# Second expert layer as three float32r products, first layer's weights fetched by DMA for each tile

## The chip, the cores and the metric

The kernel runs on one core of a Trainium2 chip. The metric is the device time of one execution in microseconds; lower is better. The core has five engines with a queue of instructions each: TensorE (PE, matrix products; its weight loads are recorded apart as PEld), VectorE (DVE), ScalarE (ACT), GpSimd (POOL) and SyncE (SP, which here only issues DMAs). They wait for each other with semaphores, all written out by hand.

## The reference

A decoder block on 8 sequences of 512 rows with 256 features: self-attention with 16 heads, cross-attention over a context with a bias matrix, and a mixture of 8 experts of which each row uses 2. Each part is followed by a layer norm. What matters here is the last part:

```python
router_logits = jnp.einsum('bth,eh->bte', x, router_w)
topk_values, topk_indices = jax.lax.top_k(router_logits, TOP_K)
topk_weights = jax.nn.softmax(topk_values.astype(jnp.float32), axis=-1).astype(x.dtype)
h1 = jnp.einsum('bth,efh->btef', x, w1) + b1          # w1: 8 x 1024 x 256
h1 = jax.nn.gelu(h1, approximate=False)
expert_outputs = jnp.einsum('btef,ehf->bteh', h1, w2) + b2   # w2: 8 x 256 x 1024
...
mixed_output = jnp.sum(topk_expert_outputs * topk_weights[..., None], axis=2)
...
x = _layernorm(x + _L0_ffn_ref(x, ...), axis=-1)
```

All inputs and the output are float32.

## The kernel before

**Attention part.** The 4096 rows are 32 units of 128 rows. `run` goes through 38 unit steps, n = -3 to 34, and in each step seven stages work on seven different units (`LEADS`: front is unit n+3, peak n+2, row n+1, soft n, attn n-1, cross n-2, route n-3). Each step has 16 slots k, and every engine's code names what it does in which slot; that alone sets the order on an engine's queue. Slots 0, 2, .. 14 have a pair of score products (L790 for the maximum, L795 for the exponentials; float32r on 32 rows of the array). The route stage chooses two experts for each row and scatters rows to `sorted_x` in DRAM, sorted by expert. From step 30 on no peak stage is left, from 32 on no soft stage: what runs then is the end of the pipeline, a chain of small steps for the last units (y1 L1078, z L1151, x1 L893, its transpose, cross scores, router). After it DVE makes a table (L1209): for each of 71 tiles its expert and where its rows start.

**Expert part.** A tile is 128 sorted rows of one expert; `run_tiles` goes through 71 of them. In step t, PE transposes the rows of tile t+1 (L832), does the first layer of tile t (L843: 8 x 2 products with 128x128 weights from `w1f` and 128 columns of rows) and the second layer of tile t-1 (L856: 8 products, hidden values as 128x128 weights, 256 columns of `w2`). ACT does the Gelu in 8 pieces (L986). DVE copies the expert's first-layer weights out of `arena1` to one of two buffers `w1f` (L1221), copies the transposed rows (L1223), and makes the weighted result `yo` (L1239). POOL adds `yo` to `sums` in DRAM with a scatter (L634), each after the one before has landed. SP fetches the rows of a tile three steps ahead (L519).

**Memory.** `arena1` and `arena2` hold 64 KB per partition each. During attention they hold working buffers (`prob` and `halves` fill `arena2`); later `arena1` holds all of w1, `arena2` all of w2, 1 MB per expert. SP loads an expert's part when the buffers under it are free: w1 of experts 5 to 7 in steps 0 to 2, the other 13 in steps 29 to 32 (L472, L476).

**Last layer norm** (`L531` on). The sums come back in 8 groups of 4 rows per partition. Per group DVE does the statistics (L1256 to L1263), POOL the root (L641), DVE two of the four rows (L1270) and ACT the other two (L997), with two buffers for the statistics in turn.

## Time and profile before

| | |
|---|---|
| Median of 3 runs | 1443.72 us (1441.68 to 1443.93) |
| Profiled execution, its own time | 1446.84 us |
| Its span in the profile | 1445.0 us |
| TensorE clock granted, mean | 0.95 of full (2.4 GHz) |
| Busy: PE / PE weight loads / DVE / ACT / POOL | 90% / 63% / 57% / 47% / 29% |
| Moved by DMA | 119.05 MB |

The profile is one execution. Spans are those of a hardware profiler; ends of matrix products are modelled, and a product's record starts with its weight load where that could not be done earlier. A fp32 product has two records, a float32r product one. "Idle before" is the time that an engine stood still just ahead of an instruction, with what ended it. Times of the profiled execution and of the median differ by 3.1 us, 0.2%.

### The profile page before, as it was taken

The numbers are of one execution on the slowest core, as the hardware profiler recorded it, in microseconds if no ns is written. First come the engines' busy times: TensorE is split into PE (matmuls) and PEld (weight loads), VectorE is DVE, ScalarE is ACT, GpSimd is POOL, SyncE is SP. The second block draws the span as 40 slices with busy tenths as digits, with TensorE's granted clock in tenths as the row PEclk, the third lists the DMA queues.
The fourth block names the chain that finished last, engine by engine and source line by source line (L and its number), as shares of the span: only waits on it lengthen the run. The fifth ranks groups of instructions, "written<-read, shape, count | busy, mean of one in ns | idle before, by whom it ended". The sixth has DMA issues, their size and how long they took to land.

```text
span 1445.0 us, 29247 instructions
## 1 busy us (share of the span) xinstructions
PE 1304.2 (90%) x8862; PEld 907.2 (63%) x8863; DVE 829.4 (57%) x2277; ACT 680.2 (47%) x1451; POOL 420.7 (29%) x560
## 2 busy tenths in 40 slices
PE   4789999999999999999998965999999999999990
PEld 1334555555545555555554444999999999999980
DVE  2567887878787878787877334333333333333325
ACT  0056666666666666666666532333333333333322
POOL 3012233333333232323233123222222222222222
PEclk7599999999999999999999876999999999999995
DMA  5233323232323232323223443222222222222216
GB/s 141 83 102 138 102 69 107 74 103 78 98 83 101 80 100 81 99 82 99 82 91 115 157 197 91 46 37 36 36 36 36 36 36 36 36 36 36 36 19 236
DMA packets 93310, 119.05 MB, mean 82 GB/s; under 512 B 29760, under 2 KB 68928, under 8 KB 91040
## 3 DMA queue, kind: packets, MB, share of 16 engines
q1 hardware_dynamic: 79440, 98.79, 21.8%
q0 software_dynamic: 13776, 19.09, 7.8%
q8 instruction: 49, 0.80, 0.2%
q14 instruction: 45, 0.37, 0.1%
HBM read 59.62 MB, written 31.93 MB: 63 GB/s over the span
## 4 chain that ended last, share of the span: by engine, by line
PE 82%; DVE 10%; issue 3%; DMA 2%; ACT 1%; SPq 1%; POOL 0%; POOLq 0%; ACTq 0%; DVEq 0%
PE p_pv L856 17%; PE p_pm L790 11%; PE p_pm L843 9%; PE p_pe L843 9%; PE p_pv L815 8%; PE p_pz L663 5%; PE p_pz L717 4%; PE p_pz L753 4%; DVE b_nmx L1167 4%; PE p_pz L695 3%; PE p_pz L745 2%; PE p_pz L730 2%; PE p_pz L703 2%; DVE b_arena L1056 1%; PE p_pz L710 1%
## 5 line engine op out<-in xcount | busy, mean ns | idle before, releaser
L968 ACT ACTIVATE b_arena<-p_pe 128x1024 f32<-128x1024 f32 x256 | 262.3, 1024 | 208.8 <-PE p_pe L795 205.0
L1167 DVE TENSOR_REDUCE b_nmx<-p_pm 128x2 f32<-128x1024 f32 x256 | 311.8, 1218 | 75.7 <-PE p_pm L790 74.2
L856 PE MATMUL p_pv<-b_arena,b_kx 128*128 x1136 | 256.8, 379 | 0.0
L634 POOL DMA_INDIRECT sums<-b_vx,b_kept x71 | 143.5, 2022 | 356.8 <-DVE b_vx L1239 317.7
L856 PEld LDWEIGHTS p_pv<-b_arena,b_kx 128*128 128x128 f32 x1136 | 210.5, 190 | 25.7
L790 PE MATMUL p_pm<-b_halves 32*128 32x512 f32 x1024 | 194.9, 456 | 31.6 <-DVE b_nmx L1167 19.2
L1239 DVE SCALAR_TENSOR_TENSOR b_vx<-p_pv,b_kept,b_bw 128x256 f32<-128x256 f32 x71 | 34.3, 484 | 305.5 <-PE p_pv L856 227.1
L795 PE MATMUL p_pe<-b_halves 32*128 32x512 f32 x1024 | 190.6, 448 | 4.0 <-ACT b_arena L968 4.0
L986 ACT ACTIVATE b_kx<-p_pm,b_b 128x128 f32<-128x128 f32 x288 | 82.3, 369 | 173.5 <-PE p_pm L843 173.4
L790 PEld LDWEIGHTS p_pm<-b_halves 32*128 32x128 f32 x1024 | 80.3, 189 | 130.8 <-DVE b_nmx L1167 79.4
L986 ACT ACTIVATE b_kx<-p_pe,b_b 128x128 f32<-128x128 f32 x280 | 80.0, 369 | 169.6 <-PE p_pe L843 169.6
L564 POOL TENSOR_TENSOR b_rs<-b_ve,b_half 128x1 f32<-128x1 f32 x96 | 59.2, 617 | 274.4 <-DVE b_ve L1020 274.4
L843 PE MATMUL p_pm<-b_x1t,b_arenaf 128*128 128x128 f32 x1152 | 136.2, 277 | 0.0
L843 PEld LDWEIGHTS p_pm<-b_x1t,b_arenaf 128*128 128x128 f32 x1152 | 133.3, 194 | 0.1
L843 PE MATMUL p_pe<-b_x2t,b_arenaf 128*128 128x128 f32 x1120 | 130.8, 275 | 0.0
L815 PE MATMUL p_pv<-b_arena 128*17 128x512 f32 x1024 | 128.8, 598 | 0.0
L843 PEld LDWEIGHTS p_pe<-b_x2t,b_arenaf 128*128 128x128 f32 x1120 | 127.8, 192 | 0.0
L1221 DVE COPY b_arenaf<-b_arena 128x2048 f32 x71 | 87.1, 1227 | 41.9 <-issue 37.1
L795 PEld LDWEIGHTS p_pe<-b_halves 32*128 32x128 f32 x1024 | 77.5, 185 | 12.8 <-ACT b_arena L968 8.2
L663 PE MATMUL p_pz<-b_arena 128*128 128x512 f32 x128 | 71.8, 689 | 10.9 <-POOL b_before L557 10.9
L591 POOL TENSOR_TENSOR b_arena<-b_arena 128x512 fp32r<-128x512 f32 x32 | 41.5, 1298 | 135.4 <-ACT b_arena L913 135.4
L609 POOL DMA_INDIRECT sorted_x<-b_pl,b_slot x64 | 65.6, 1026 | 20.3 <-issue 15.4
(156 smaller groups left out, 1734.6 us busy)
## 6 DMA issues: line engine op xcount, KB each, us to landing
b_halves<-b_arena SPq DMA_DIRECT2D x128, 128.0 KB
b_arena<-in_w SPq DMA_DIRECT2D x16, 1024.0 KB, 6.2
b_xg<-sorted_x SPq DMA_DIRECT2D x71, 129.0 KB, 2.1
b_halves<-b_arena SPq DMA_DIRECT2D x32, 256.0 KB
b_phi<-in_phi SPq DMA_DIRECT2D x32, 256.0 KB, 2.9
values<-b_arena SPq DMA_DIRECT2D x32, 136.0 KB, 1.7
b_arena<-values SPq DMA_DIRECT2D x128, 34.0 KB, 2.1
b_arena<-in_xt SPq DMA_DIRECT2D x32, 128.0 KB, 2.3
```

The lines of the kernel that those rows point to most:

```text
L609: pool.indirect_dma_start(sorted_x, bass.IndirectOffsetOnAxis(ap=slot[:, g, c:c + 1], axis=0), pl[:, g, c, :], None, bounds_check=NE * REG ...
L634: pool.indirect_dma_start(sums, bass.IndirectOffsetOnAxis(ap=kept[:, t.r, 1:2].bitcast(U32), axis=0), yo[:, t.r % 2, :], None, bounds_chec ...
L663: last = nc.tensor.matmul(pz[:, 0, :], xt[:, front.r, e, :], wqkv[:, e, 0:2 * E], start=e == 0, stop=e == ET - 1)
L790: done = nc.tensor.matmul(pm[:, i, :], q[peak.r][r, j * P:j * P + P], k[peak.r][r, :], start=first, stop=last)
L795: done = nc.tensor.matmul(pe_[:, i, :], k[soft.r][r, j * P:j * P + P], q[soft.r][r, :], start=first, stop=last)
L815: nc.tensor.matmul(osum[OW * h:OW * h + VW, :], vs[:, u.r, h, jj * VW:jj * VW + VW], prob[:, (jj * HEADS + h) * S:(jj * HEADS + h + 1) * S ...
L843: last = nc.tensor.matmul(hbank[:, c // 4, (c % 4) * P:(c % 4) * P + P], w1f[:, t.r % 2, e * FF + c * P:e * FF + c * P + P], xT[:, e, :], ...
L856: last = nc.tensor.matmul(pv[:, o.r % 2, 0:E], hidden[o.r % 2][:, c * P:c * P + P], arena2[:, bass.ds(expert * (FC * E) + c * E, E)], star ...
L968: act.activation(prob[:, c0:c0 + 2 * S], pe_[:, :, :].rearrange("p a s -> p (a s)"), ACT.Exp, scale=0.25).then_inc(s_exp, 1)
L986: last = act.activation(hidden[t.r % 2][:, c * P:c * P + P], (pm, pe_)[t.r % 2][:, c // 4, (c % 4) * P:(c % 4) * P + P], ACT.Gelu, bias=b1 ...
L1167: dve.tensor_reduce(nmx[:, peak.r % 2, c0:c0 + NJ + 1:NJ], pm[:, :, :], AX.X, ALU.max, negate=True).then_inc(s_red, 1)
L1221: dve.tensor_copy(w1f[:, n.r % 2, :], w1[:, bass.ds(expert * (ET * FF), ET * FF)]).then_inc(s_fw, 1)
```

## The change

1. **Second layer.** Hidden values and w2 are each split into a high part (rounded to float32r by an ACT copy) and a low part (what the rounding left, by a DVE subtraction, again float32r). The product is high x high + high x low + low x high, three float32r products where one fp32 product stood.
2. **w2** is loaded to `arena1` in steps 0 to 3 (experts 4 to 7), 29 (0 to 2) and 32 (3), and split in 16 pieces of 128x1024: ACT pieces in slots named by `HIGHS`, DVE pieces in slots named by `LOWS`. The high parts go to `arena2`, the low parts over the loaded words in `arena1`.
3. **w1** is no longer kept. SP fetches 1 MB per tile straight to `w1f`, two tiles ahead; the DVE copy L1221 is gone.
4. **Buffers.** The hidden values move to `xin` and `vx`, their high parts to `kx`, the low parts to four small buffers; `xv` moves to `xg`.
5. **Last layer norm.** ACT does all four rows of a group, and the statistics have a place for each group, so nothing waits for a reuse.

```diff
+        w2 = arena1[:, :].rearrange("p (e c n) -> p e c n", e=NE, c=FC)
+        w2_high, w2_low = rounded("w2_high", NE * FC * E, "arena2"), rounded("w2_low", NE * FC * E, "arena1")
...
+        SPLITS = [(e, c) for e in (4, 5, 6, 7, 0, 1, 2, 3) for c in range(2)]
+        HIGHS = [(UNITS - 3, 9), (UNITS - 3, 13), (UNITS - 2, 9), (UNITS - 2, 13), (UNITS - 1, 9), (UNITS - 1, 13),
+                 (UNITS, 3), (UNITS, 4), (UNITS, 5), (UNITS, 6), (UNITS, 9), (UNITS, 10), (UNITS, 12), (UNITS, 13),
+                 (UNITS, 14), (UNITS, 15)]
+        LOWS = [(UNITS - 2, 7), (UNITS - 2, 9), (UNITS - 1, 7), (UNITS - 1, 9), (UNITS, 2), (UNITS, 3),
+                (UNITS, 6), (UNITS, 7), (UNITS, 9), (UNITS, 10), (UNITS, 12), (UNITS, 13), (UNITS, 14), (UNITS, 15),
+                (UNITS + 1, 2), (UNITS + 1, 3)]
...
+            def fetch_w1(t):
+                if not t.real():
+                    return
+                expert = sp.value_load(table[0:1, 1, bass.ds(at(t.n), 1)], min_val=0, max_val=NE - 1)
+                if not t.among_first(2):
+                    sp.wait_ge(s_fh, at(2 * t.n - 2))
+                sp.dma_start(w1f[:, t.r % 2, :].rearrange("p (k f) -> p k f", k=ET),
+                             a["w1"][bass.ds(expert, 1)].rearrange("o p k f -> p (o k) f")).then_inc(s_fw[t.r], 16)
...
+            sp.wait_ge(s_pv5, UNITS)
+            fetch_w1(Unit(0, 0, TILES))
             for g in range(2):
                 sp.wait_ge(s_sc[g], 32 * UNITS // 2)
             fetch(Unit(0, 0, TILES))
             fetch(Unit(0, 1, TILES))
-            run_tiles(sp, lambda t: fetch(t.plus(3)))
+
+            def tile(t):
+                fetch(t.plus(3))
+                fetch_w1(t.plus(2))
...
                     for c in range(FC):
                         if c % 4 == 0:
-                            pe.wait_ge(s_fg, at(2 * o.n + 1 + c // 4))
-                        last = nc.tensor.matmul(pv[:, o.r % 2, 0:E], hidden[o.r % 2][:, c * P:c * P + P],
-                                                arena2[:, bass.ds(expert * (FC * E) + c * E, E)], start=c == 0, stop=c == FC - 1)
+                            pe.wait_ge(s_fl, at(2 * o.n + 1 + c // 4))
+                        h = hidden_high[o.r % 2][:, c * P:c * P + P]
+                        low = hidden_low[o.r % 2][c // 4][:, c % 4 * P:c % 4 * P + P]
+                        high, rest = (w[:, bass.ds(expert * (FC * E) + c * E, E)] for w in (w2_high, w2_low))
+                        nc.tensor.matmul(pv[:, o.r % 2, 0:E], h, high, start=c == 0, stop=False)
+                        nc.tensor.matmul(pv[:, o.r % 2, 0:E], h, rest, start=False, stop=False)
+                        last = nc.tensor.matmul(pv[:, o.r % 2, 0:E], low, high, start=False, stop=c == FC - 1)
...
+                        act.wait_ge(s_fg, at(2 * t.n + 1 + c // 4))
+                        bank = slice((c - 3) * P, (c + 1) * P)
+                        act.activation(hidden_high[t.r % 2][:, bank], hidden[t.r % 2][:, bank], ACT.Copy).then_inc(s_fe, 1)
...
-                for u in range(LAST // 2, LAST):
+                for u in range(LAST):
...
-                dve.tensor_copy(w1f[:, n.r % 2, :], w1[:, bass.ds(expert * (ET * FF), ET * FF)]).then_inc(s_fw, 1)
...
+                if t.real():
+                    for c in range(2):
+                        bank = slice(c * FC * P // 2, (c + 1) * FC * P // 2)
+                        dve.wait_ge(s_fe, at(2 * t.n + 1 + c))
+                        dve.tensor_tensor(hidden_low[t.r % 2][c][:], hidden[t.r % 2][:, bank],
+                                          hidden_high[t.r % 2][:, bank].bitcast(F32), ALU.subtract).then_inc(s_fl, 1)
```

The built order shows what that makes of the queues. On PE, inside the tile loop, the second layer before (an ISA row reads the address of an expert's weights into a register; two of the eight products):

```order
L856 ISA
L856 MATMUL p_pv<-b_arena,b_kx 128x256
L856 ISA
L856 MATMUL p_pv<-b_arena,b_kx 128x256
L832 MATMUL p_pz<-b_identf,b_xg 128x128 x2
```

and with the change:

```order
L884 ISA
L884 MATMUL p_pv<-b_w_high,b_hidden_high_53 128x256
L885 REGISTER_ALU
L885 MATMUL p_pv<-b_w_low,b_hidden_high_53 128x256
L886 MATMUL p_pv<-b_w_high,b_hidden_low_57 128x256
```

Each fp32 product became three single ones, the first two with the same weights in the array. On DVE, unit step 32, from the last router step (L1118) over y1 (L1078) to z (L1151), before:

```order
L1118 TENSOR_TENSOR b_chosen<-b_oh 128x8
L1078 TENSOR_TENSOR b_y<-p_pz,b_xb 128x256
L1015 BN_STATS b_st<-b_y 128x6
L1018 BN_AGGR b_mv<-b_st 128x2
L1020 TENSOR_SCALAR b_ve<-b_mv 128x1
L1125 SCALAR_TENSOR_TENSOR b_z<-b_y,b_mv,b_gamma 128x256
L1128 TENSOR_TENSOR b_base<-p_pv,b_cnt 128x8
L1129 TENSOR_TENSOR b_cnt<-b_cnt,p_pv 128x8
L1151 SCALAR_TENSOR_TENSOR b_z<-b_z,b_rs,b_xb 128x256
```

and with the change, where L1161 is the old L1118, L1121 y1 and L1194 z:

```order
L1161 TENSOR_TENSOR b_chosen<-b_oh 128x8
L1210 TENSOR_TENSOR b_w_low<-b_arena,b_w_high 128x1024 x2
L1121 TENSOR_TENSOR b_y<-p_pz,b_xb 128x256
L1058 BN_STATS b_st<-b_y 128x6
L1061 BN_AGGR b_mv<-b_st 128x2
L1063 TENSOR_SCALAR b_ve<-b_mv 128x1
L1168 SCALAR_TENSOR_TENSOR b_z<-b_y,b_mv,b_gamma 128x256
L1210 TENSOR_TENSOR b_w_low<-b_arena,b_w_high 128x1024
L1171 TENSOR_TENSOR b_base<-p_pv,b_cnt 128x8
L1172 TENSOR_TENSOR b_cnt<-b_cnt,p_pv 128x8
L1210 TENSOR_TENSOR b_w_low<-b_arena,b_w_high 128x1024
L1194 SCALAR_TENSOR_TENSOR b_z<-b_z,b_rs,b_xb 128x256
```

Four of the subtraction pieces stand in that chain now; others stand before the router's steps and behind z. On SP, inside the tile loop, one tile's share of the queue with the change (before, it ended with the row fetch, L519):

```order
L522 TENSOR_LOAD b_table
L522 ISA x2
L523 TENSOR_LOAD b_table
L523 ISA x2
L524 ISA
L529 ISA
L529 DMA b_xg<-sorted_x 128x258
L534 TENSOR_LOAD b_table
L534 ISA x2
L537 ISA
L537 DMA b_arenaf<-in_w 128x2048
```

The weights' fetch (L537) stands behind the row fetch of a later tile, on the same queue.

## Rows read from the trace of the kernel before

**Rows 1.** The page, first part: busy us (share of the span) xinstructions.

```profile
PE 1304.2 (90%) x8862; PEld 907.2 (63%) x8863; DVE 829.4 (57%) x2277; ACT 680.2 (47%) x1451; POOL 420.7 (29%) x560
```

**Rows 2.** Chain that ended last, in order of time, tiles: start us, us, what.

```profile
883.28 0.49 SPq L512
...
889.88 5.21 PE p_pm L843 x32
...
931.54 3.57 PE p_pm L843 x32
935.12 3.46 PE p_pv L856 x16
938.79 3.57 PE p_pe L843 x32
```

**Rows 3.** Timeline of PE, a score pair: start us, us, engine line op out<-in.

```profile
502.95 0.49 PE L790 MATMUL p_pm<-b_halves 32*128 32x512 f32 x1
...
503.28 0.39 PE L790 MATMUL p_pm<-b_halves 32*128 32x512 f32 x1
...
503.61 1.13 PE L668 MATMUL p_pz<-b_arena 128*128 128x256 f32 x4
```

**Rows 4.** Timeline of the weight loads (PEld) of the same score pair.

```profile
502.94 0.18 PEld L790 LDWEIGHTS p_pm<-b_halves 32*128 32x128 f32 x1 [0.76 <-DVE b_nmx L1167]
...
503.05 0.18 PEld L790 LDWEIGHTS p_pm<-b_halves 32*128 32x128 f32 x1
```

**Rows 5.** Timeline of PE: fp32 transposes, then bf16; and a tile's transposes.

```profile
829.06 0.60 PE L736 MATMUL p_pz<-b_identf,b_arenaf 128*128 128x128 f32 x4
829.50 0.17 PE L740 MATMUL p_pv<-b_chosen,b_before 128*128 128x8 bf16 x1
...
1105.10 0.38 PE L832 MATMUL p_pz<-b_identf,b_xg 128*128 128x128 f32 x2
```

**Rows 6.** Groups by line and shape, ACT and DVE: busy us, mean ns, idle before.

```profile
L986 ACT ACTIVATE b_kx<-p_pm,b_b 128x128 f32<-128x128 f32 x288 | 82.3, 369 | 173.5 <-PE p_pm L843 173.4
L913 ACT ACTIVATE b_arena<-b_arena 128x512 fp32r<-128x512 f32 x32 | 21.0, 656 | 33.1 <-DVE b_arena L1056 33.1
...
L1167 DVE TENSOR_REDUCE b_nmx<-p_pm 128x2 f32<-128x1024 f32 x256 | 311.8, 1218 | 75.7 <-PE p_pm L790 74.2
L1221 DVE COPY b_arenaf<-b_arena 128x2048 f32 x71 | 87.1, 1227 | 41.9 <-issue 37.1 <-PE p_pm L843 4.8
L1071 DVE CUSTOM_DVE_ANT_0 b_arenaf<-p_pz,b_arenaf 128x512 f32<-128x512 f32 x32 | 22.1, 691 | 68.7 <-PE p_pz L717 68.7
```

**Rows 7.** DMA: loads; a busy stretch (PEclk, DMA share, GB/s last); scatters 1100 to 1200.

```profile
b_arena<-in_w SPq DMA_DIRECT2D x16, 1024.0 KB, 6.2
...
790.00:800.00 10.00, 8.43 (x42) 4.97 (x40) 1.55 (x12) 7.08 (x14) 4.07 (x8) 0.83 0.96 369
...
L634 POOL DMA_INDIRECT sums<-b_vx,b_kept x14: 1542/2258/2301, 1099.6 to 1193.8; - x14
...
DMA to landing us min/median/max: 3.7/4.4/4.5
```

**Rows 8.** Timeline of DVE and ACT at the pipeline's end, unit steps 32 and 33.

```profile
848.87 0.48 DVE L1151 SCALAR_TENSOR_TENSOR b_z<-b_z,b_rs,b_xb 128x256 f32<-128x256 f32 x1 [0.32 <-POOL b_rs L564]
...
851.29 0.60 ACT L893 ACTIVATE b_x<-b_z,b_ofs,b_rs 128x256 f32<-128x256 f32 x1 [4.27 <-POOL b_ofs L572]
```

**Rows 9.** Timeline of all engines, last scatter and last layer norm.

```profile
1408.15 1.54 POOL L634 DMA_INDIRECT sums<-b_vx,b_kept  x1 [3.00 <-DMA sums<-b_vx,b_kept]
...
1419.51 1.09 ACT L997 ACTIVATE b_arena<-b_arena,b_fnb,b_frs 128x256 f32<-128x256 f32 x2 [19.33 <-DVE b_fnb L1267]
...
1420.70 1.40 DVE L1256 BATCH_NORM_STATS2 b_fst<-b_arena 128x6 f32<-128x256 f32 x4 [0.58 <-ACT b_arena L997]
...
1422.70 0.73 DVE L1270 TENSOR_SCALAR b_arena<-b_arena,b_fmv,b_frs 128x256 f32<-128x256 f32 x2
...
1440.76 1.09 ACT L997 ACTIVATE b_arena<-b_arena,b_fnb,b_frs 128x256 f32<-128x256 f32 x2 [0.29 <-DVE b_fnb L1267]
```

More of the change, by code:

```diff
@@ L139, in carve, with rounded @@
             return arena[:, carved[arena.name] - words:carved[arena.name]]
+        def rounded(name, words, under, at_word=0):
+            return nc.alloc_sbuf_tensor_at("b_" + name, [P, words], F32R, offset=placed_at[under] + 4 * at_word)
         def square(t):
@@ L229, in build_decoder @@
         xgt = x1t, x2t
-        hidden = [kx[:, 0:FC * P], kx[:, FC * P:2 * FC * P]]
+        hidden = [xin[:, :, :].rearrange("p u e -> p (u e)"), vx[:, FC * P:2 * FC * P]]
+        hidden_high = [rounded(f"hidden_high{g}", FC * P, "kx", g * FC * P) for g in range(2)]
+        hidden_low = [[rounded(f"hidden_low{2 * g + c}", FC * P // 2, names[c]) for c in range(2)] for g, names in enumerate((("ot", "mrow"), ("xb", "y1")))]
         bw = sb("bw", [P, E], F32)
@@ L234, in build_decoder @@
         fout = arena1[:, GROUPS * LAST * E:2 * GROUPS * LAST * E].rearrange("p (a e) -> p a e", e=E)
-        fst = sb("fst", [P, 2, LAST, 6], F32)
-        fmv = sb("fmv", [P, 2, LAST, 2], F32)
-        fve = sb("fve", [P, 2, LAST], F32)
-        frs = sb("frs", [P, 2, LAST], F32)
-        fnb = sb("fnb", [P, 2, LAST], F32)
+        rest = [arenaf[:, 0:GROUPS * LAST * 6], arenaf[:, 1024:1024 + GROUPS * LAST * 2]]
+        fst, fmv = (t.rearrange("p (g a w) -> p g a w", g=GROUPS, a=LAST) for t in rest)
+        fve, frs, fnb = (arenaf[:, 2048 + 512 * n:2048 + 512 * n + GROUPS * LAST].rearrange("p (g a) -> p g a", g=GROUPS) for n in range(3))
         pm = ps("pm", [P, 2, S], F32)
@@ L325, in build_decoder @@
         s_sc = [sem(f"rows_scattered{g}") for g in range(2)]
-        s_w1 = sem("w1_loaded")
-        s_w2 = sem("w2_loaded")
+        s_w2 = [sem(f"w2_loaded{e}") for e in range(NE)]
+        s_w2h = sem("w2_high_parts")
+        s_w2l = sem("w2_low_parts")
         s_b = sem("expert_biases_loaded")
@@ L337, in build_decoder @@
         s_fm = sem("tile_weights_kept")
-        s_fw = sem("w1_fetched")
+        s_fw = [sem(f"w1_fetched{g}") for g in range(4)]
+        s_fe = sem("hidden_high_banks")
+        s_fl = sem("hidden_low_banks")
         s_fh = sem("hidden_banks")
@@ L525, in _ @@
             fetch(Unit(0, 1, TILES))
-            run_tiles(sp, lambda t: fetch(t.plus(3)))
+            def tile(t):
+                fetch(t.plus(3))
+                fetch_w1(t.plus(2))
+            run_tiles(sp, tile)
             sp.wait_ge(s_fs, 16 * TILES)
@@ L969, in iteration @@
                     side(k, st_)
+                    part = split(HIGHS, soft, k)
+                    if part:
+                        i, e, c, words = part
+                        act.wait_ge(s_w2[e], 16)
+                        if e >= 4:
+                            act.wait_ge(s_qkt, 16 * (UNITS - 7 + e))
+                        else:
+                            act.wait_ge(s_pv, 16 * UNITS - 12 + 4 * e)
+                        act.activation(w2_high[:, words], arena1[:, words], ACT.Copy).then_inc(s_w2h, 1)
             run(iteration)
@@ L1268, in _ @@
                                              op0=ALU.mult, op1=ALU.mult).then_inc(s_nb, 1)
-                    for u in range(LAST // 2):
-                        last = dve.tensor_scalar(fout[:, g * LAST + u, :], tot[:, g * LAST + u, :], fmv[:, i, u, 0:1], frs[:, i, u:u + 1],
-                                                 ALU.subtract, ALU.mult)
-                    last.then_inc(s_ly, 1)
     return nc
```

71 lines of the change are left out of this document (32 added, 39 removed).

## The prediction

> **What bounds the kernel now.** I read the totals by engine first: TensorE (PE) is busy 1304.2 of 1445.0 us, and every other engine far less [rows 1]. Then the chain of waits in order of time, because totals mix stages. From 889.88 us to the end of the last tile it holds nothing but PE work: per tile 32 pieces of L843 in 3.57 us (first expert layer), 16 of L856 in 3.46 us (second layer) and two transposes in the remaining 0.22; L843 of one tile starts 7.25 us after that of the tile before [rows 2]. So each of the 71 tiles costs 7.25 us, PE never waits there, and DVE, ACT and the DMAs cost nothing as long as they stay below the tile's period. Two stretches have other limits: the pipeline's end ahead of the tiles, a long chain of small steps over all engines (table at 883.28, first tile at 889.88 [rows 2]), and the last layer norm, a ring of DVE and ACT [rows 9]. The edit touches all three.
>
> **The second layer.** Eight fp32 products of 256 columns become 24 float32r products of 256 columns. An fp32 product is recorded twice: 16 records in 3.46 us are 0.216 us each, 32 records with 128 columns in 3.57 us are 0.112 each [rows 2]. So a record streams its columns two times, and L843 tells what one weight load of 128x128 with 256 streamed columns costs, load hidden: 0.112. A float32r product has one record. No row shows one on the whole array with 256 columns. The nearest is L790, 32 rows by 512 columns: its weight loads follow each other in 0.11 us (502.94, 503.05) [rows 4], its second product starts 0.33 after the first (502.95, 503.28) [rows 3]. I read 0.33 as 0.11 for the first, uncovered load and 0.22 for 512 columns streamed once; then 256 columns take 0.11, as long as a load. The two transposes of L832, with 128 columns each, also stand 0.11 apart (0.38 for both, 0.27 for one [rows 5]): the load is what sets that pace. Taken: 0.112, from the L843 row, so 24 x 0.112 = 2.68 us a tile in place of 3.46, 0.775 less, times 71 = **-55.0 us**. Lower end 0.109 (the transposes): 2.62, another -4.5. Upper ends: if the whole 0.33 were streaming, 256 columns would take 0.165; if float32r streamed twice like L856, 0.216.
>
> By the Trainium skill (FP8 and Floating Point Precision, TensorE Precision Notes) a true fp32 product needs four passes and a 4-byte operand read at reduced precision is native to the array. By that rule alone the layer would take 3/4 of L856's 3.46, 2.6 us, and the sum would come 6 us lower; the L790 reading agrees with one pass, but only for 32-row tiles.
>
> A change of kind between products may leave a gap. After L790's second product (0.22 from 503.28, so 503.50) L668 starts at 503.61 [rows 3], with its load uncovered: 0.11 + 0.11. There the tiling changes too. Where only the type changes, fp32 to bf16, L736 to L740, four transposes of 0.11 from 829.06 are followed at 829.50 with no gap [rows 5]. I take 0 for the two changes per tile; the other end is 0.44.
>
> **What must keep up with 6.47 us.** PE's period becomes 7.25 - 0.775 = 6.47. ACT: eight Gelus of at most 0.37 and two new copies to float32r of 0.66 (L913) [rows 6] are 4.3. DVE loses the 1.23 us copy of L1221 and gains two subtractions of 128x512, 0.69 each by L1071 [rows 6]; about 3 us in all. In latency: the second half of the first layer ends 3.57 into the tile, four Gelus, copy and subtraction end near 6.6, and the second layer of that tile starts only at 3.57 + 2.68 + 0.22 + 3.57 = 10.0. The subtraction does stand ahead of the previous tile's result on DVE's queue, which delays that by about 0.8 us; nothing on PE waits for it in less than a tile.
>
> **First-layer weights by DMA.** 1 MB a tile. Loads of that size land after 6.2 us and fill the 16 engines: 0.96 busy at 369 GB/s, so 2.8 us of pure transfer [rows 7]. The fetch for a tile is issued when the tile two before has finished its first layer and must land 2 x 6.47 - 3.57 = 9.4 us later. Covered, and one per 6.47 us is under half of the engines. If that cover went, each microsecond of lateness would be one on each tile. SP's queue gains one table read, one wait and one DMA per tile; behind the wait stands the fetch of input rows, needed over a tile later.
>
> **The pipeline's end.** 16 pieces (half an expert each) are rounded on ACT and subtracted on DVE, six and four of them before unit step 32, where PE has other work. DVE: a 128x1024 operation takes 1.22 (L1167) [rows 6]; ACT I take at 1.05. In step 32 four DVE pieces matter: two stand just ahead of y1 (L1078) and two more between it and z (L1151, 848.87) [rows 8]. An earlier one pushes the router's steps by 1.2, then two of 1.2 and the ACT pieces' small delay: y1 comes 4.0 later; the next two hide partly behind POOL's root: z comes 6.0 later, so x1 (L893, 851.29 [rows 8]) too. One more piece before the other unit's y2 and one before its statistics delay the rows that ACT writes next by another 2.4, and the transpose of x1 stands behind them on ACT's queue. **+8.4**. Bounds: 0, if waits elsewhere absorb them, and 16 x 1.22 = 19.5, if none hides. The pieces in steps 29 to 31, where PE is nearly full: **+1.5** (0 to 5). Expert 3's load is issued at the start of step 32 and lands 6.2 later; its readers are the last pieces of that step, later than that. Taken out is some weight traffic in those steps, worth nothing, as no wait ended on it.
>
> **The first tile.** The weights' fetch goes out ahead of the rows' on the same queue: from about 884 it lands 6.2 later, the rows just behind, and the first layer starts near 892 in place of 889.9: **+2.3** (0 to 5).
>
> **The end.** After the last tile the two results are scattered one after the other (the second waits for the first, L634 at 1408.15 [rows 9]); with the shorter tiles this chain ends 1.0 later against PE's end: **+1.0**. In the layer norm a group took 3.31 us: DVE starts the statistics at 1420.70, has its half of the rows at 1422.70 for 0.73, and waits 0.58 for ACT [rows 9]. Without rows and wait DVE's part is 2.0. ACT does two rows in 1.09 [rows 9], so four in 2.2, which sets the pace, and no buffer is reused: ACT starts at 1419.5 and needs 8 x 2.2, which ends at 1437.1 in place of 1441.85 (1440.76 + 1.09) [rows 9]: **-4.7**. If its waits show between groups, 0.1 each, it is -3.9. The eight groups' 8 MB, in and out, then move in some 24 us, 350 GB/s, still under the 369 of [rows 7].
>
> **Sum.** The profiled execution took 1446.84: -55.0 + 8.4 + 1.5 + 2.3 + 1.0 - 4.7 = -46.5, so 1400.3. The median of the runs is 3.1 lower than that execution, 1443.72, which gives 1397.2; I predict **1397**.
>
> **Rivals.**
> A: the gaps at the change of type are there. +0.22 to +0.44 a tile, +16 to +31: 1413 to 1428. For: L668's gap. Against: L740 has none. 8%.
> B: the scatter becomes the bound. Each waits for the one before and takes 4.4 us to landing, 3.7 at best [rows 7]. If all of a weight transfer falls into it, 4.4 + 2.8 = 7.2 a tile, which saves only 0.05 x 71: 1443.7 - 3.6 + 8.5 = 1449; with half of it, 5.8, nothing is lost. Against: the fetch is issued at 3.6 in the tile and lands by 9.8, the scatter starts near 7.8 and its data go 1.5 to 2.3 later, so they meet for half a microsecond. 6%. The scatter's issue takes 1.54 us at least and 2.26 at the median [rows 7]; the short ones stand at the end, where no L1221 runs beside them. The Trainium skill (Advanced Engine Details and Errata, GPSIMD Details) says that GpSimd shares an interface with DVE and conflicts with DVE instructions of two SBUF inputs as well. The new subtractions are such, so by that rule the issue stays long and B has its 7.2; without it the chain would be 3.7 + 2.8 = 6.5, PE's own period, and B would fall. I kept the long one.
> C, the slower side: float32r on the whole array costs more than a pass plus a hidden load. Place: L884 to L886. At 0.165 the layer takes 3.96, +0.50 a tile, +35.5 + 8.5: 1488; at 0.216, 5.18 and 1574. It decides from 0.139 a product on, where 24 of them cost 3.34 and the 8.5 us of the other terms eat the rest. For: only 32-row tiles with 512 columns are on record, and 0.33 stands there. Against: the load spacing explains 0.11 of it. 11%.
> That the change doesn't do what it says has no separate case: the built order has 24 single products per tile.
>
> **Chances and range.** Forecast case 75%, its own range 1387 to 1412 (the load pace, the bounds of the pipeline's end and the first tile). A's upper end is taken in: **1387 to 1428**, which leaves out C, B and the tails of the forecast, about 2 in 10. A measurement of this kernel tells apart about 0.2%, 3 us. Faster 85% (forecast, A, the milder part of B), within it 3% and slower 12% (C, the rest of B).
>
> **What would show it.** Records of L884 to L886, one per product, 0.11 apart and 2.68 a tile; L843 starting every 6.47; no idle PE in the tiles, so fetches that land in time; ACT copies of 0.66 and DVE subtractions of 0.69; the table near 893 in place of 883.3 and the first layer near 902; groups of the last norm 2.2 apart. A PE idle after each first layer would speak for a late fetch; products 0.16 or 0.22 apart with PE full for C; scatters back to back for B. What makes the forecast wrong is above all the pace of a float32r product that no row of before shows.

## The result and the profile after

| | before | after |
|---|---|---|
| Median | 1443.79 us (1441.68 to 1443.93) | 1421.83 us (1414.68 to 1423.22, 4 runs) |
| Ratio, 95% interval | 1 | 0.9845 (0.9818 to 0.9873) |
| Span of the profiled execution | 1445.0 us | 1420.9 us |

Faster by 22 us, and inside the range, but less than half of the 46.5 us that were forecast. One of the four executions, 1414.68, is 6 to 9 us shorter than the other three; the profile shows one of the longer ones, and why they differ is not shown. The page's busy row of the changed kernel, beside [rows 1]:

```profile
PE 1262.7 (89%) x9430; PEld 898.9 (63%) x9431; DVE 854.8 (60%) x2348; ACT 788.3 (55%) x1625; POOL 391.3 (28%) x560
```

PE is still the busiest, but it lost 41.5 us of work and only 24.1 of span: part of the gain was handed back as idle time. The timeline of PE in one tile of the changed kernel (start us, us, engine line operation, tiles), beside [rows 2]:

```profile
1101.01 0.28 PE L885 MATMUL p_pv<-b_w_low,b_hidden_high 128*128 x1
1101.13 0.29 PE L886 MATMUL p_pv<-b_w_high,b_hidden_low 128*128 x1
1101.25 0.28 PE L884 MATMUL p_pv<-b_w_high,b_hidden_high 128*128 x1
1101.37 0.28 PE L885 MATMUL p_pv<-b_w_low,b_hidden_high 128*128 x1
...
1102.21 0.29 PE L886 MATMUL p_pv<-b_w_high,b_hidden_low 128*128 x1
1102.33 0.38 PE L857 MATMUL p_pz<-b_identf,b_xg 128*128 128x128 f32 x2
1102.55 3.74 PE L868 MATMUL p_pe<-b_x2t,b_arenaf 128*128 128x128 f32 x32
1106.04 0.37 PE L884 MATMUL p_pv<-b_w_high,b_hidden_high 128*128 x1
1106.24 0.28 PE L885 MATMUL p_pv<-b_w_low,b_hidden_high 128*128 x1
```

Read the starts, not the lengths: records of products overlap. The products stand 0.12 apart (24 in 2.86 us, 0.119 each; 0.112 was forecast), and there is no hole at either change of type: L857 follows L886 after 0.12, and the first layer with the first product behind it takes 3.69 us (1102.55 to the L885 at 1106.24), which is 3.57 and 0.12. The first layer starts every 6.65 us in place of 7.25; forecast was 6.47.

The rest of the missing gain stands at one place, a few tiles after the start. Timelines of POOL, DVE and PE there, changed kernel; in brackets the idle time ahead and what ended it:

```profile
887.91 0.97 POOL L645 DMA_INDIRECT sorted_x<-b_pad,b_padto  x1 [0.30 <-issue]
891.36 0.97 POOL L645 DMA_INDIRECT sorted_x<-b_pad,b_padto  x1 [2.47 <-DMA sorted_x<-b_pad,b_padto]
898.28 0.97 POOL L645 DMA_INDIRECT sorted_x<-b_pad,b_padto  x1 [5.96 <-DMA sorted_x<-b_pad,b_padto]
904.85 0.97 POOL L645 DMA_INDIRECT sorted_x<-b_pad,b_padto  x1 [5.60 <-DMA sorted_x<-b_pad,b_padto]
...
929.19 0.97 POOL L645 DMA_INDIRECT sorted_x<-b_pad,b_padto  x1 [5.16 <-DMA sorted_x<-b_pad,b_padto]
935.99 1.57 POOL L659 DMA_INDIRECT sums<-b_vx,b_kept  x1 [5.83 <-DMA sorted_x<-b_pad,b_padto]
```

```profile
939.95 0.48 DVE L1290 SCALAR_TENSOR_TENSOR b_vx<-p_pv,b_kept,b_bw 128x256 f32<-128x256 f32 x1 [14.54 <-DMA sums<-b_vx,b_kept]
...
940.47 0.42 DVE L1268 COPY b_x2t<-p_pz 128x256 f32<-128x256 f32 x1
```

```profile
940.95 5.66 PE L868 MATMUL p_pe<-b_x2t,b_arenaf 128*128 128x128 f32 x32 [8.94 <-DVE b_x2t L1268]
```

Eight scatters (L645) write the padding rows of the eight experts, each after the one before has landed. The same scatters in the kernel before (L620 there):

```profile
880.65 0.97 POOL L620 DMA_INDIRECT sorted_x<-b_pad,b_padto  x1 [0.30 <-issue]
884.01 1.62 POOL L620 DMA_INDIRECT sorted_x<-b_pad,b_padto  x1 [2.39 <-DMA sorted_x<-b_pad,b_padto]
...
894.14 0.97 POOL L620 DMA_INDIRECT sorted_x<-b_pad,b_padto  x1 [3.32 <-DMA sorted_x<-b_pad,b_padto]
...
911.86 1.57 POOL L634 DMA_INDIRECT sums<-b_vx,b_kept  x1 [2.52 <-DMA sorted_x<-b_pad,b_padto]
```

Now a megabyte of weights is on its way to each tile, the waits grow from 2.4 to 3.3 us to as much as 6.0, and the first result scatter (L659) comes 48.1 us after the first padding scatter in place of 31.2. Results have two buffers, so DVE cannot write a third one (L1290) until the first has landed, and behind it on DVE's queue stands the copy of transposed rows that PE needs (L1268). PE is idle for 8.94 us. Then the first layer takes 5.41 us to the next product's record (946.36), where 3.49 is the steady figure between the same two points (1102.55 to 1106.04). The window row of that piece (the columns: engines' busy us and counts, granted clock, DMA share, GB/s) has the clock at 0.66 on average; PE has stood still since 932.01, and the granted clock is at the lower level, 1.2 GHz, from 934.5 to 944.8 and at 2.4 GHz from there:

```profile
940.95:946.60 5.65, 5.65 (x34) 5.65 (x35) 2.35 (x7) 1.63 (x5) 2.68 (x2) 0.66 0.31 47
```

From 925.17 to 949.50 two tiles take 24.3 us in place of 13.3: 11.0 us, once.

The whole difference, from starts in the two traces:

| stretch | forecast | measured |
|---|---|---|
| up to unit step 31 | +1.5 | -3.1 (start-up, see below) |
| steps 32, 33 up to the table | +8.4 | +10.4 |
| table to the first tile | +2.3 | +2.1 |
| first tile to last product, without the stall | -55.0 | -41.6 |
| stall at tiles 3 to 5 | none | +11.0 |
| last scatters | +1.0 | +3.5 |
| last layer norm | -4.7 | -6.4 |
| sum | -46.5 | -24.1 |

The -3.1 is a constant shift that is there in every unit from the first on; over the profiles of all kernels here the same early instruction (the ACT copy L908) lies between 115.5 and 121.0 us, whatever was edited. It is no effect of the change.

### The profile page after: what moved, and what is told of

The parts are those of the page before. It is cut to its first block and busy times, and to the rows that moved or that the text cites. A ratio compares the mean times of both kernels' runs of the same rounds, so it can differ in the third digit from the quotient of the medians.

```text
span 1420.9 us, 31647 instructions
## 1 busy us (share of the span) xinstructions
PE 1262.7 (89%) x9430; PEld 898.9 (63%) x9431; DVE 854.8 (60%) x2348; ACT 788.3 (55%) x1625; POOL 391.3 (28%) x560
## 5 line engine op out<-in xcount | busy, mean ns | idle before, releaser
L659 POOL DMA_INDIRECT sums<-b_vx,b_kept x71 | 110.1, 1551 | 351.8 <-DVE b_vx L1290 247.3
L884 PE MATMUL p_pv<-b_w_high,b_hidden_high 128*128 x568 | 165.3, 291 | 0.0
L886 PE MATMUL p_pv<-b_w_high,b_hidden_low 128*128 x568 | 161.1, 284 | 0.0
L885 PE MATMUL p_pv<-b_w_low,b_hidden_high 128*128 x568 | 160.1, 282 | 0.0
L1290 DVE SCALAR_TENSOR_TENSOR b_vx<-p_pv,b_kept,b_bw 128x256 f32<-128x256 f32 x71 | 34.3, 484 | 194.9 <-DMA sums<-b_vx,b_kept 194.8
L1026 ACT ACTIVATE b_vx<-p_pe,b_b 128x128 f32<-128x128 f32 x280 | 79.8, 368 | 115.6 <-PE p_pe L868 115.5
L1026 ACT ACTIVATE b_xin<-p_pm,b_b 128x128 f32<-128x128 f32 x288 | 82.1, 368 | 107.6 <-PE p_pm L868 107.6
L884 PEld LDWEIGHTS p_pv<-b_w_high,b_hidden_high 128*128 128x128 f32 x568 | 108.3, 191 | 0.0
L885 PEld LDWEIGHTS p_pv<-b_w_low,b_hidden_high 128*128 128x128 f32 x568 | 107.2, 189 | 0.0
L886 PEld LDWEIGHTS p_pv<-b_w_high,b_hidden_low 128*128 128x128 f32 x568 | 106.6, 188 | 0.0
```

The costliest lines, as they stand in the source:

```text
L659: pool.indirect_dma_start(sums, bass.IndirectOffsetOnAxis(ap=kept[:, t.r, 1:2].bitcast(U32), axis=0), yo[:, t.r % 2, :], None, bounds_chec ...
L884: nc.tensor.matmul(pv[:, o.r % 2, 0:E], h, high, start=c == 0, stop=False)
L885: nc.tensor.matmul(pv[:, o.r % 2, 0:E], h, rest, start=False, stop=False)
L886: last = nc.tensor.matmul(pv[:, o.r % 2, 0:E], low, high, start=False, stop=c == FC - 1)
L1026: last = act.activation(hidden[t.r % 2][:, c * P:c * P + P], (pm, pe_)[t.r % 2][:, c // 4, (c % 4) * P:(c % 4) * P + P], ACT.Gelu, bias=b1 ...
```

## Experiments

All against the kernel before, run beside them; "alone" means one edit of the kernel named.

**The fetch alone.** The kernel before, with its fp32 second layer and old layer norm, and the first-layer weights fetched by DMA for each tile:

```diff
+                sp.dma_start(w1f[:, t.r % 2, :]..., a["w1"][bass.ds(expert, 1)]...).then_inc(s_fw[t.r], 16)
-                dve.tensor_copy(w1f[:, n.r % 2, :], w1[:, bass.ds(expert * (ET * FF), ET * FF)]).then_inc(s_fw, 1)
```

> The kernel before with one part of the change: first-layer weights by DMA for each tile; second layer in fp32, old last norm, w2 loaded as before. Theory P (pad chain): POOL's eight scatters of padding rows each wait for the one before to land; a landing now queues behind a 1 MB weight transfer, so the chain grows from about 27 us to 48 us and the first result scatters start late. With tiles of 7.25 us I expect the same one-off pause of PE near the fifth tile, 5 to 11 us, the first tile about 2 us later, and 7.25 us a tile otherwise: 1443.8 + 7 to 13 = 1451 to 1457. Rival F (late weight fetch): PE pauses because a fetch lands late; then several tiles are longer than 7.25 us and PE is released by the weights' DMA. If the pause belongs to float32r or to the splitting alone, there is none here and the time is 1444 to 1447.

Measured: 1449.94 us, ratio 1.0046 (1.0027 to 1.0064). Timeline of PE, the first layers of two tiles in a row (L855 here):

```profile
912.81 3.74 PE L855 MATMUL p_pm<-b_x1t,b_arenaf 128*128 128x128 f32 x32
...
924.63 6.02 PE L855 MATMUL p_pe<-b_x2t,b_arenaf 128*128 128x128 f32 x32 [4.41 <-DVE b_x2t L1232]
```

The stall is there without any float32r product; first layers start at 912.81, 924.63 and 934.16, 6.9 us more than two tiles. The first result scatter comes 43.8 us after the first padding scatter. All later tiles take 7.25 us and the fp32 products keep 0.216. So the transfers cost PE nothing per tile, and something once.

**Padding scatters together.** The changed kernel, the eight scatters issued without waiting for each other; SP waits for all of them before the first row fetch.

```diff
+            pool.wait_ge(s_padd, 32)
             for e in range(NE):
-                pool.wait_ge(s_padd, 16 * (e + 2))
```

> The changed kernel, with the eight padding scatters issued one after the other without waiting for landings; SP waits for all of them ahead of the first row fetch. Theory P: the pause near the fifth tile (11.0 us in the profile of the changed kernel) goes, the first tile starts 3 to 5 us later, 1421.8 - 11 + 4 = about 1415, and the result scatters start right with the first result. Rival F: the pause stays, 1425 or more.

Measured: 1411.91 us, ratio 0.9781 (0.9759 to 0.9803), 9.9 us less than the changed kernel. POOL's timeline:

```profile
885.09 0.97 POOL L644 DMA_INDIRECT sorted_x<-b_pad,b_padto  x1 [0.31 <-issue]
...
894.04 0.97 POOL L644 DMA_INDIRECT sorted_x<-b_pad,b_padto  x1 [0.30 <-issue]
918.37 1.57 POOL L658 DMA_INDIRECT sums<-b_vx,b_kept  x1 [23.36 <-DVE b_vx L1289]
```

POOL now waits for the result, not the result for POOL. Every tile from the second on takes 6.65 and the stall is gone. Two more things moved: the first tile starts 15.9 us after the table in place of 8.8 (3 to 5 us more were expected, 7.1 came), since SP waits for all eight; and at the end the last result scatter is issued 3.5 us after the last product in place of 6.3. In the changed kernel a scatter starts about 7 us behind its result all through the tiles, one scatter in arrears since the stall; before, it was 0.9. That is most of the +3.5 at the end. Not every stall leaves as much: the four other kernels below that have it (half load, 512 columns, bf16 parts, new places) run 2.3 to 4 us behind and issue their last scatter 3.7 to 4.4 after the last product. There the third result scatter landed after 3.9 to 4.1 us, in the changed kernel after 7.15.

This kernel also shows what the traffic does to a result scatter, since its scatters change their place halfway. Its landings from 950 to 1120, then from 1180 to 1300, with 197 GB/s and tiles of 6.65 in both:

```profile
DMA to landing us min/median/max: 3.7/3.8/5.7
```

```profile
DMA to landing us min/median/max: 5.4/5.8/6.2
```

In the first stretch a scatter is issued 2 us ahead of a weights' fetch, about where the prediction had put it, and lands as fast as without traffic. In the second it is issued within 0.4 us of the fetch and lands 0.7 to 1.1 after it. So the traffic by itself does not lengthen the landing; the place beside the fetch does. Why it changes its place near tile 39 is not shown.

**Half a weight load.** The changed kernel, the second layer's weight loads cut to 64 of 128 columns, which leaves out rows 64 to 127 of every tile.

```diff
-                        h = hidden_high[o.r % 2][:, c * P:c * P + P]
+                        h = hidden_high[o.r % 2][:, c * P:c * P + P // 2]
```

> The changed kernel with the second layer's 24 products using 64 of the 128 hidden columns as weights, so that rows 64 to 127 of every tile are left out; columns streamed stay 256. The products stand 0.119 us apart in the changed kernel. Theory L (the load of 128x128 float32r sets the pace): a load of half as many columns takes half the time, and the pace falls to 0.107 to 0.110, tiles to 6.4 us. Rival S (streaming 256 columns plus a fixed cost of about 12 ns for each product): the pace stays 0.119 and tiles stay 6.66.

Measured: 1412.39 us (one run); products 0.117 apart, tiles 6.61. The records of the weight loads fall from 0.19 to 0.13 and the pace by 0.002 of 0.119: it is not the load that sets it. The 9 us less are mostly a table earlier by 3, relative to the last unit step without pieces, a start-up earlier by 1, the 0.05 per tile and 2 at the last scatters.

**Products of 512 columns.** The changed kernel, with high and low weights side by side, so that high x high and high x low are one product with one load.

```diff
-                        nc.tensor.matmul(pv[:, o.r % 2, 0:E], h, high, start=c == 0, stop=False)
-                        nc.tensor.matmul(pv[:, o.r % 2, 0:E], h, rest, start=False, stop=False)
+                        nc.tensor.matmul(pv[:, o.r % 2, :], h, pair, start=c == 0, stop=False)
```

> The changed kernel with high x high and high x low made one product of 512 columns (w2's high and low half side by side), 16 products a tile in place of 24, one more DVE operation of 0.48 a tile. Streamed columns stay the same, loads fall by a third. Theory L: 8 x 0.22 + 8 x 0.12 = 2.7 us a tile in place of 2.87, 0.15 less, time 1421.8 - 11 = about 1411. Rival S with a fixed 12 ns a product: 8 x 12 ns less, 0.10 a tile, -7, about 1415. If streaming itself is slower than 2.4 GHz (0.119 for 256 columns, so 0.238 for 512), 8 x 0.238 + 8 x 0.119 = 2.86 and nothing changes.

Measured: 1415.78 us, ratio 0.9822 (0.9792 to 0.9852); tiles 6.605. Timeline of PE:

```profile
1102.09 0.39 PE L887 MATMUL p_pv<-b_w_both,b_hidden_high 128*128 x1
1102.32 0.28 PE L888 MATMUL p_pv<-b_w_both,b_hidden_low 128*128 x1
1102.44 0.40 PE L887 MATMUL p_pv<-b_w_both,b_hidden_high 128*128 x1
```

512 columns take 0.23 and 256 take 0.12 (means 0.234 and 0.118): the time goes with the columns, at 0.457 ns each. The 0.15 a tile of theory L and the 0.10 of a fixed cost per product are both out, 0.05 was gained. An fp32 record of L856 takes 0.216 for its 256 columns; if it streams them twice, as the prediction read it, that is 0.42 ns each.

**The fetch made small.** The changed kernel with 32 of every 1024 columns of the weights fetched and the rest left out.

```diff
-                sp.dma_start(w1f[:, t.r % 2, :].rearrange("p (k f) -> p k f", k=ET),
+                sp.dma_start(w1f[:, t.r % 2, :].rearrange("p (k f) -> p k f", k=ET)[:, :, 0:32],
```

> The changed kernel, with the fetch of the first layer's weights per tile cut from 1024 to 32 columns of each of the 128 rows' two blocks of K; the rest of the weights is left out, so that tiles compute with what lies in the buffer. Theory S (float32r products themselves take 0.119 us a 256 columns): products stay 0.118 to 0.120 apart, tiles stay 6.65 apart. Theory D (the array's operand reads are slowed by the DMA writes of 1 MB a tile): products 0.112 apart, tiles 6.5 apart. Theory P on the stall (the eight scatters of padding rows wait one for the other and each is held up by the 1 MB transfers) says that the stall of 11 us in tiles 3 to 5 is gone or under 3 us, the pads landing 3.5 to 4 us apart. Without it and with S: 1421.8 - 11 = 1411; with D as well 1399.

Measured: 1403.02 us (one run). Its steady stretch, below that of the changed kernel (same columns):

```profile
1100.00:1200.00 100.00, 100.00 (x874) 100.00 (x873) 39.27 (x107) 52.88 (x152) 23.18 (x16) 1.00 0.65 197
```

```profile
1100.00:1200.00 100.00, 100.00 (x874) 100.00 (x873) 40.49 (x106) 52.64 (x150) 23.13 (x15) 1.00 0.28 44
```

A quarter of the traffic, the same 874 records in 100 us and the same 6.65 per tile: theory D is out. The padding scatters land quickly again and the stall is gone, as theory P said; of the 19.7 us between the two spans, 11.0 are the stall, 5.4 a table that is earlier in this profile and 2.6 the last scatters:

```profile
885.90 0.97 POOL L645 DMA_INDIRECT sorted_x<-b_pad,b_padto  x1 [2.40 <-DMA sorted_x<-b_pad,b_padto]
889.57 0.97 POOL L645 DMA_INDIRECT sorted_x<-b_pad,b_padto  x1 [2.70 <-DMA sorted_x<-b_pad,b_padto]
...
911.48 1.57 POOL L659 DMA_INDIRECT sums<-b_vx,b_kept  x1 [2.46 <-DMA sorted_x<-b_pad,b_padto]
```

The landings of the result scatters in the same stretch, the changed kernel, whose scatters stand beside the fetch, then this one:

```profile
DMA to landing us min/median/max: 5.0/5.8/6.2
```

```profile
DMA to landing us min/median/max: 3.6/3.8/3.9
```

**bf16 parts.** The changed kernel, high and low parts kept as bf16 in place of float32r.

```diff
-            return nc.alloc_sbuf_tensor_at("b_" + name, [P, words], F32R, offset=placed_at[under] + 4 * at_word)
+            return nc.alloc_sbuf_tensor_at("b_" + name, [P, words], BF16, offset=placed_at[under] + 4 * at_word)
```

> The changed kernel with the high and low parts of hidden values and second-layer weights kept as bf16 in place of float32r: the same 24 products of 128x128 by 256 columns a tile, the same copies and subtractions in number and shape (the result is less exact). Theory F (the 0.119 us is float32r's own streaming rate, 0.457 ns a column against the 0.421 of the fp32 records): bf16 products follow each other at 0.109 to 0.112, and the second layer takes 2.65 instead of 2.87. Theory G (0.119 is what any product with this load and 256 columns costs beside two switches of weights): they stay 0.118 to 0.120 apart and tiles 6.65. If F holds, PE's own period falls to 6.43, and the chain of result scatters is put to the test: a scatter is issued 0.68 after the result, lands 5.8 after its issue, and the next waits for that, about 6.5 a tile. So tiles should be 6.45 to 6.6 with some waits of PE on results or none: 1421.8 - 70 x 0.1 to 0.22 = 1407 to 1415.

Measured: 1399.20 us, ratio 0.9711 (0.9686 to 0.9736), 22.6 less than the changed kernel. Timeline of PE:

```profile
1101.91 0.27 PE L884 MATMUL p_pv<-b_w_high,b_hidden_high 128*128 x1
1102.02 0.27 PE L885 MATMUL p_pv<-b_w_low,b_hidden_high 128*128 x1
1102.13 0.27 PE L886 MATMUL p_pv<-b_w_high,b_hidden_low 128*128 x1
1102.24 0.27 PE L884 MATMUL p_pv<-b_w_high,b_hidden_high 128*128 x1
```

0.109 each, and 0.24 less per tile (6.412), 17 us over 70: theory F. The bf16 weight loads are shorter too (records of 0.10 against 0.19), but the half load has shown that this is worth 0.002 or so. The other 5 to 6 us are a start-up and table earlier by 3.8 and 2 less at the last scatters. The expectation was wrong on one side: I had counted on the scatter chain to hold tiles near 6.5, 1407 at best. It did not, although 64 of the 71 scatters wait for the one before to land: the landings became shorter with the tile. Their median is 6.4 us with tiles of 7.25 (the fetch alone), 5.8 with 6.65 and 5.6 with 6.41, about 0.8 below the tile's period each time. Read with the two stretches of the kernel with the padding scatters together, a scatter that has come to stand beside the fetch lands behind it, and the fetch follows PE. No run moved the fetch by itself, so this stays a reading.

**The split's places.** The changed kernel with the pieces moved away from the steps that the router waits behind.

```diff
-                 (UNITS, 3), (UNITS, 4), (UNITS, 5), (UNITS, 6), (UNITS, 9), (UNITS, 10), (UNITS, 12), (UNITS, 13),
-                 (UNITS, 14), (UNITS, 15)]
+                 (UNITS, 7), (UNITS, 7), (UNITS, 12), (UNITS, 13), (UNITS, 14), (UNITS, 15),
+                 (UNITS + 1, 6), (UNITS + 1, 6), (UNITS + 1, 6), (UNITS + 1, 6)]
```

> The changed kernel with the sixteen pieces of the split (rounding on ACT, subtraction on DVE) put at other places of unit steps 32 to 34, away from the pieces that y1, z and x1 of the last unit wait behind. If these pieces are what delays the table (+10.4 us in the comparison of traces, +8.4 in the prediction), it is finished 8 to 10 us earlier, near 881 to 883, and the kernel takes 1412 to 1414. If the delay is another (the subtraction of the low part at the very end, or the weights' load), it stays at 890 and the kernel at 1422. The stall of 11 us at tiles 3 to 5 should stay as it is in either case, since the padding scatters and the weights' fetches start earlier together.

Measured: 1410.66 us, ratio 0.9763 (0.9739 to 0.9787), 11.2 less than the changed kernel. DVE, the table's last write, changed kernel and this one:

```profile
890.32 0.18 DVE L1257 TENSOR_SCALAR b_table<-b_tabf 1x71 int32<-1x71 f32 x1
```

```profile
884.68 0.18 DVE L1256 TENSOR_SCALAR b_table<-b_tabf 1x71 int32<-1x71 f32 x1
```

This profile's start-up was 3.1 later, so the table is 8.8 earlier relative to it and 1.6 behind the kernel before. The pieces cost what they cost because of where they stand. The stall was 10.2, and the last scatters took 2.5 less.

**The new layer norm alone**, in the kernel before.

```diff
-                for u in range(LAST // 2, LAST):
+                for u in range(LAST):
```

> The kernel before with the last layer norm of the change alone (all sixteen... eight groups' statistics in buffers of their own, all four rows of a group normalised on ACT). The prediction's term is -4.7 us: about 1439 beside 1443.8. The comparison of the two traces gives -6.4 for the stretch from the first statistics' input (1415.46) to the end, which would be 1437.4. A rival, that the stretch only became shorter because the scatters ahead of it ended later (the +3.5 of the changed kernel) and so the loads of the first groups were already there, gives -3: 1441. ACT's pairs of rows should follow each other at 2.2 us per group.

Measured: 1436.87 us, ratio 0.9952 (0.9933 to 0.9971), -6.9. The rival of -3 is out. The timeline of ACT shows what the forecast had too high; the row beside it in [rows 9] has 1.09 for two rows:

```profile
1414.09 16.02 ACT L995 ACTIVATE b_arena<-b_arena,b_arenaf 128x256 f32<-128x256 f32 x32 [19.32 <-DVE b_arenaf L1263]
```

32 rows in one piece take 16.02, 2.0 per group and not 2.2; from the first statistics to the end 23.15 us (1410.05 to 1433.2) against 29.5.

**Combinations.** Pads together, new places and 512-column products:

> The changed kernel with the padding scatters issued together, the split's pieces at other places, and the products of the high hidden part with the high and low weights as one product of 512 columns. If the three are independent: 1421.8 - 9.9 (pads, as measured) - 9 (places, if the table is that much earlier) - 3.5 (tiles at 6.605 in place of 6.657) = 1399.4. If the places bring nothing: 1408. First layer near 892 to 894, tiles 6.6 apart, no stall.

Measured: 1401.22 us, ratio 0.9703 (0.9680 to 0.9726), where 1399.4 was expected. The same without the 512-column products:

> The changed kernel with the padding scatters issued together and the split's pieces at other places, the products left as they are. Separates what the 512-column products add to the combined kernel (1401.2): by tiles of 6.657 in place of 6.605 it should be 70 x 0.05 = 3.6 slower, 1404.8. If it is 1401 or less, the 512-column products bring nothing in that company. By addition from the single runs: 1421.8 - 9.9 - 11.2 = 1400.7 if pads and places are independent; but the places alone also made the stall 1 us shorter, which cannot be gained twice, so 1402 to 1405.

Measured: 1405.12 us, ratio 0.9744 (0.9724 to 0.9764): tiles of 6.65 again, and 3.9 more, as 70 x 0.05 says. Next, the first expert's padding scatter apart:

```diff
-                                        pad[:], None, ...).then_inc(s_padd, 16)
+                                        pad[:], None, ...).then_inc(s_padd if e else s_pad0, 16)
```

> The combined kernel, but the first expert's padding scatter has a semaphore of its own, so that the first tile's rows wait for it alone and not for all eight. In the combined kernel the table is finished at 880.6 and the first row fetch is issued at 891.5, because the last of the eight scatters, issued 1.28 us apart from 878.2 on, has landed only then. Now the fetch should go out near 883 and the first tile's first layer start near 890 instead of 896.3: 1401.2 - 6.4 = 1394.8. Rival: the 1 MB fetch of the weights ahead of it on the queue is what the first layer waits for; then 1399 or more.

Measured: 1398.90 us, ratio 0.9705 (0.9680 to 0.9730), 2.3 less than without it in the medians, 4.6 in the profiled spans. The first layer starts 10.8 us after the table in place of 15.7, but then runs at a lower clock; the window rows of the first tile's first layer, without the edit, then with it:

```profile
896.32:901.48 5.16, 5.16 (x33) 5.16 (x33) 0.42 (x1) 1.49 (x2) 0.00 (x0) 0.68 0.73 254
```

```profile
890.93:896.91 5.98, 5.98 (x33) 5.98 (x33) 0.42 (x1) 2.23 (x5) 0.00 (x0) 0.58 0.47 169
```

5.16 and 5.98 us, at mean clocks of 0.68 and 0.58, where 3.57 is the steady figure: part of the 4.9 is given back. The first layer did start 4.9 earlier, so the rival, the weights' fetch ahead on the queue, was not what held it; but 1394.8 was expected and the time is 4.1 above that, and against the ratios (0.9703 and 0.9705) the gain of this last edit is not established. Last, everything with bf16 parts:

> The kernel of the bf16 parts (24 products of 256 columns, 0.109 apart) together with the two mended places: the padding scatters issued together, the first expert's with a semaphore of its own, and the split's pieces away from the steps that the router waits behind. From the 1398.9 of the same kernel with float32r and 512-column products, by tiles of 6.41 in place of 6.605: 70 x 0.195 = 13.7 less, 1385. From the bf16 kernel's 1399.2: - 11 (stall) - 6 (its table stood 97.3 after the last common point and should stand 91.0) = 1382. Theory F, that nothing but the product's pace sets the tile, says 6.41 here too. Rival: without the backlog after the stall the scatter chain of some 6.4 a tile is met by PE; tiles of 6.5 or more and 1390.

Measured: 1387.01 us (1385.49 to 1388.50), ratio 0.9623 (0.9607 to 0.9639), the fastest here; 1382 to 1385 were expected. Tiles take 6.41 with no stall; the rival of 6.5 is out.

## Why the prediction was right and wrong

**The time is inside the range by luck.** The forecast case had a range of its own, 1387 to 1412, and 1421.8 is outside it. The wider bound of 1428 was there for rival A, which did not happen. Two steps account for the miss, the pace of a product (13.4 us) and the scatters ahead of the first result (11.0 us).

**Wrong: what a float32r product costs on the whole array.** The step was "I read 0.33 as 0.11 for the first, uncovered load and 0.22 for 512 columns streamed once; then 256 columns take 0.11, as long as a load". The 512-column run has 0.234, not 0.22, and 256 columns take 0.119, more than the load. I had rounded two-decimal starts and let the load set the pace, when the streaming is the longer of the two. The layer takes 2.86 and not 2.68, 0.18 a tile with nothing rounded, 12.9 us over 71 tiles; what is left of the 13.4 missing is about the interval from the first tile to the second, 6.14 us in place of 5.47. Rival C had the direction; its point of decision, 0.139, was not reached. That the pace belongs to float32r itself rests on four runs: half a load leaves it within 0.002, a quarter of the traffic leaves it, with 512 columns the time per column is the same 0.457 ns, and bf16 in the same places has 0.109.

**Wrong by omission: the weights' cover.** The step was that the fetch "must land 2 x 6.47 - 3.57 = 9.4 us later. Covered". That holds, PE never waited for weights. But I had asked only who needs the new transfer, not who shares the DMA engines with it while eight scatters run one after the other. Rival B is that mechanism, a scatter that lands later beside a weight transfer; it put it into the steady tiles, where it cost PE nothing, and not ahead of the first result, where eight stand in a row. The sum had no term for it: it cost 11.0 us, and in this kernel 2.8 more at the end as a backlog.

**Right: no gap at the change of type** (rival A is out), and one record per product.

**Right: rival B did not decide in the tiles**, but not for the reason given. I expected the scatter and the fetch to "meet for half a microsecond". In the first part of the kernel with the padding scatters together they stand so, and the landing is 3.8. In the changed kernel the stall has moved the scatters to the start of the fetch, where they land after 5.8, and PE still never waits. Of the two sizes of the issue, 2.26 and 1.54, I had kept the long one; it is 1.54 in nearly every tile here, with the big copy gone. The Trainium skill (Advanced Engine Details and Errata, GPSIMD Details) would have it conflict with DVE instructions of two inputs. By these traces that depends on which starts first. In the changed kernel the subtraction L1276 began inside the issue and lengthened nothing (timelines of POOL and of DVE):

```profile
1372.51 1.54 POOL L659 DMA_INDIRECT sums<-b_vx,b_kept  x1 [5.10 <-DVE b_vx L1290]
```

```profile
1372.68 0.68 DVE L1276 TENSOR_TENSOR b_hidden_low<-b_vx,b_hidden_high 128x512 fp32r<-128x512 f32 x1
```

In the kernel with the new places a subtraction was already running when an issue began, and the issue took 2.05 (the same two timelines):

```profile
1086.09 2.05 POOL L660 DMA_INDIRECT sums<-b_vx,b_kept  x1 [4.61 <-DMA sums<-b_vx,b_kept]
```

```profile
1086.03 0.69 DVE L1275 TENSOR_TENSOR b_hidden_low<-b_vx,b_hidden_high 128x512 fp32r<-128x512 f32 x1 [2.62 <-ACT b_hidden_high L1032]
```

Over all kernels here with these subtractions, an issue takes 1.53 to 1.58 where the subtraction begins after it, and 1.86 to 2.06 where the subtraction had begun 0.05 to 0.25 us earlier, less the longer it had run. So the rule holds for an instruction that is running when the issue begins, and the long ones among them make the means of 1.72 in the bf16 kernel and 1.77 in the first combined one.

**Right in mechanism, sizes off: the pipeline's end.** y1 is 5.3 later relative to the start-up (4.0 forecast), z 7.2 (6.0), x1 9.2 (6.0), its transposed copy 10.4 (8.4), the table 10.4. The 2.4 forecast between x1 and its transpose came for the most part ahead of x1. Moving the pieces takes 8.8 of it back, so the cause is shown. Over the five other profiles with the pieces in these places the table is 7.3 to 9.6 later, and in two kernels that have no pieces it is 0.9 earlier than in the kernel before, so the term of 8.4 is as good as this measurement.

**Right: the first tile**, +2.1 for +2.3. **Too pessimistic: steps 29 to 31**, 0 for +1.5: PE was the bound there and the pieces fell into idle time of ACT and DVE. **Right in mechanism: the last norm**, -6.4 for -4.7: ACT set the pace, but four rows in a run cost 2.0, since the 1.09 of [rows 9] holds the start of a group. **Too small: the last scatters**, +3.5 for +1.0, for the backlog; in the other kernels with short tiles the last scatter is 3.5 to 4.4 behind the last product against 2.9 before, about the +1.0.

By the Trainium skill (FP8 and Floating Point Precision, TensorE Precision Notes) the layer would have taken an estimated 3/4 of 3.46, 2.6 us. The trace has 2.86 with float32r and 2.62 (24 x 0.109) with bf16: the rule of passes fits the two-byte type here, not float32r.

## What to carry to other kernels

When a transfer is added, list every chain of small dependent DMAs that runs at the same time, and price each link by its wait for a landing under traffic (here 2.5 to 6.0 us in place of 2.4 to 3.3), not only the consumer of the new transfer. Here that decided in the serial set-up phase: the same slow landings cost the steady loop nothing, since PE had other work there. And where a forecast multiplies one instruction by 1,700, a price read off two-decimal starts of another shape needs its own range: 0.112 and 0.119 are 6% apart and were over a quarter of the forecast gain. And a range that was widened for one rival says nothing for the forecast when the time falls into the widened part.

## What the runs showed of the hardware

- A float32r product with 128x128 weights takes 0.119 us for 256 columns and 0.234 for 512; a bf16 one 0.109 for 256. An fp32 product of 256 columns has two records of 0.216. With half the weight columns the float32r product takes 0.117.
- A scatter of 128 rows by POOL lands 3.8 us after its issue where a 1 MB fetch is issued 2 us behind it, and 5.8 where it is issued together with the fetch, at 197 GB/s both times; with 44 GB/s of traffic it is 3.8.
- PE stood still for 8.94 us; after that the first layer ran at a mean granted clock of 0.66, first at 1.2 and then at 2.4 GHz, and took 1.9 us more than at 2.4 GHz throughout. A stall costs more than its idle time: of the 11.0 us here, 8.94 were idle.
- The issue of such a scatter takes 1.54 us. It took up to 2.06 where a two-input DVE subtraction of 128x512 (0.69 us) was already running, and 2.25 to 2.30 where an fp32 copy of 128x2048 (1.23 us) had begun 0.3 to 0.4 us earlier. A subtraction that began inside the issue lengthened neither.
